# Layer 0 of a two-layer attention kernel: maxima and factors reach their rows by DMA through DRAM, with a new plan of the row tiles

**Profile.** How to read it: one execution, slowest core, us unless ns; L and a number is a source line. 1 busy time by engine, 2 the same in 40 slices (tenths; PEclk the granted TensorE clock), 3 DMA queues, 4 the chain that set the end, 5 groups by cost and what they waited for, 6 DMA issues and landing times.

```text
span 604.9 us, 7868 instructions; the slowest of 8 cores (600.6 to 604.9 us)
## 1 busy us (share of the span) xinstructions
PE 578.6 (96%) x2544; PEld 389.1 (64%) x2544; DVE 462.5 (76%) x764; ACT 463.5 (77%) x1001; POOL 415.2 (69%) x341
## 2 busy tenths in 40 slices
PE   7999999999989999999999999999998999999997
PEld 3667677677768777776777777687765534444433
DVE  2888986887797687659889766959868778888654
ACT  1887899999799999989999998866555625545662
POOL 4585999975388787668658656666677833856763
PEclk9999999999999999999999999999999979999999
DMA  8920000000000000000000000000000000000101
GB/s 217 314 90 1 0 1 1 1 0 2 0 1 1 2 1 2 0 1 1 1 1 2 0 2 0 1 0 2 0 1 1 0 1 1 2 18 17 36 18 52
DMA packets 5319, 11.92 MB, mean 20 GB/s; under 512 B 832, under 2 KB 1696, under 8 KB 4768
## 3 DMA queue, kind: packets, MB, share of 16 engines
q1 hardware_dynamic: 5280, 11.44, 6.1%
HBM read 9.34 MB, written 2.10 MB: 19 GB/s over the span
## 4 chain that ended last, share of the span: by engine, by line
PE 69%; DVE 18%; ACT 6%; issue 4%; DMA 2%; POOL 0%; SPq 0%; DVEq 0%; ACTq 0%
PE mx L689 11%; DVE negmax L1187 9%; PE acc_own L741 7%; PE acc_own L742 7%; PE acc_own L743 7%; PE rest L841 7%; PE st L721 7%; PE rest L759 4%; PE rest L760 3%; DVE p_hi L1222 3%; ACT mx L1016 2%; PE st L816 2%; PE acc_own L816 2%; PE rest L768 2%; DMA x_oth<-in_x 2%
## 5 line engine op out<-in xcount | busy, mean ns | idle before, releaser
L614 POOL TENSOR_TENSOR p_lo<-e_t,p_hi 128x512 fp32r<-128x512 f32 x214 | 279.6, 1324 | 115.9 <-DVE p_hi L1222 68.2
L1187 DVE TENSOR_REDUCE negmax<-mx 128x1 f32<-128x512 f32 (+1 forms) x350 | 240.2, 698 | 88.9 <-PE mx L689 83.7
L1051 ACT ACTIVATE e_t<-st 128x512 f32<-128x512 f32 x256 | 154.2, 604 | 32.3 <-PE st L721 31.5
L1016 ACT ACTIVATE mx<-mx,negmax 128x512 f32<-128x512 f32 (+1 forms) x222 | 152.1, 685 | 25.8 <-DVE negmax L1187 24.0
L689 PE MATMUL mx<-k_stack,q_stack 96*128 96x512 f32 x342 | 142.5, 431 | 12.1 <-ACT mx L1016 5.6
L623 POOL TENSOR_TENSOR s<-e 128x512 f32<-128x512 f32 x59 | 77.1, 1335 | 45.2 <-PE rest L847 44.2
L741 PE MATMUL acc_own<-p_hi,xt_hi 128*128 128x512 f32 x256 | 106.8, 417 | 1.0 <-DVE y L1245 0.6
L689 PEld LDWEIGHTS mx<-k_stack,q_stack 96*128 96x128 f32 x342 | 63.8, 190 | 62.5 <-ACT mx L1016 23.0
L721 PE MATMUL st<-q_stack,k_stack 98*128 98x512 f32 x256 | 102.3, 401 | 1.3 <-ACT e_t L1051 1.0
L742 PE MATMUL acc_own<-p_hi,xt_lo 128*128 128x512 f32 x256 | 100.9, 394 | 0.0
L743 PE MATMUL acc_own<-p_lo,xt_hi 128*128 128x512 f32 x256 | 100.6, 393 | 0.0
(11 more groups left out here) (165 smaller groups left out, 640.4 us busy)
## 6 DMA issues: line engine op xcount, KB each, us to landing
xt_raw<-in_xt SPq DMA_DIRECT2D x4, 1024.0 KB, 17.7
x_own<-in_x SPq DMA_DIRECT2D x4, 512.0 KB, 10.1
x_oth<-in_x SPq DMA_DIRECT2D x4, 512.0 KB, 11.2
out<-y SPq DMA_DIRECT2D x6, 256.0 KB, 2.4
out<-y SPq DMA_DIRECT2D x4, 128.0 KB, 2.0
w_vn_sb<-in_w_vn SPq DMA_DIRECT2D x1, 256.0 KB, 6.4
w_v_sb<-in_w_v SPq DMA_DIRECT2D x1, 256.0 KB, 14.5
w_all_sb<-in_w_all SPq DMA_DIRECT2D x1, 224.0 KB, 2.9
```

The source lines that it names most:

```text
L614: eng.tensor_tensor(p_lo[:, t % RING, :], e_t[:, t % RING, :], p_hi[:, t % RING, :].bitcast(F32), ALU.subtract).then_inc(lo_ok["pool"], 1)
L1016: eng.activation(row_bank(k), row_bank(k), ACT.Exp, bias=negmax[:, kind, s, c:c + 1], accum_out=lpart[:, kind, s, c:c + 1]).then_inc(rowsu ...
L1051: eng.activation(e_t[:, t % RING, :], st[:, t % 2, :], ACT.Exp).then_inc(exp_ok, 1)
L1187: eng.tensor_reduce(negmax[:, maxima_of(unit), s, c:c + 1], row_bank(k), AX.X if unit != NOWN else AX.XY, ALU.max, negate=True)\
```

**Timings so far.**

| what | before |
| --- | --- |
| median of 3 runs | 606.39 us (605.23 to 662.75) |
| the profiled execution | 606.83 us, span 604.9 us (core 1; all cores 600.6 to 604.9) |
| granted TensorE clock, all cores | 0.994 to 1.000 |
| busy: PE, PEld, DVE, ACT, POOL | 578.6, 389.1, 462.5, 463.5, 415.2 us |
| longest shares of the chain that ended last | PE 69%, DVE 18%, ACT 6%, issue 4%, DMA 2% |

**Computes.**

```python
# layer 0; x is (4, 256, 4096) after the reshape, D = 32
q = einsum('dc,bcn->bdn', q_weight, xf)
k = einsum('dc,bcn->bdn', k_weight, xf)
v = einsum('oc,bcn->bon', v_weight, xf)
attn = softmax(einsum('bdi,bdj->bij', q, k), axis=-1)
x = gamma * einsum('bcj,bij->bci', v, attn) + x
# layer 1, on the new x
f, g, h = wf @ x + bf, wg @ x + bg, wh @ x + bh
attn = softmax(einsum('bcq,bck->bqk', f, g), axis=-1)
x = (wv @ einsum('bck,bqk->bcq', h, attn) + bv) * gamma1 + x
```

**Modification.** For units 1 to 7 the two maximum columns, and for all units of layer 0 the column of the factor, are written to DRAM by a DMA with 4-byte elements, and read back by a second DMA as rows (the factor to all 128 partitions). The transposes on TensorE and ScalarE's copies of these are gone; gamma is multiplied in by VectorE's instruction that takes the sums. Row tiles may use a third bank (`aux`) in slots where no stage of the plan has it. The slots at which rows and stages run are shifted by 1 or 2, rows of a few slots are placed otherwise within their slot (`ROWS_IN`), and the split of tiles among the engines (`SPLITS`) is new: the high half is made by ScalarE in 95 slots (before 112) and by VectorE in 161 (before 143).

```diff
-EARLY = ((8, 0, 5, 3, 16, 31), (8, 6, 7, 7, 17, 25), (9, 0, 4, 7, 21, 31), (8, 5, 6, 7, 5, 18))
+EARLY = ((9, 0, 4, 7, 23, 31), (8, 5, 6, 7, 7, 16), (8, 0, 5, 3, 16, 29), (8, 6, 7, 7, 18, 23))
-OWN_AT, OTHER_AT, LAST_AT, LAST_STEPS = ((3, 5, 7, 19), (3, 0, 1, 9), (13, 13, 14, 23), (1, 1, 1, 1, 2, 3))
-OWN_ROWS, OTHER_ROWS, FACTOR_AT = ((11, 27), (7, 23), (16, 11))
+OWN_AT, OTHER_AT, LAST_AT, LAST_STEPS = ((3, 5, 7, 20), (5, 2, 1, 8), (13, 13, 15, 23), (1, 1, 1, 1, 2, 3))
+OWN_ROWS, OTHER_ROWS, FACTOR_AT = ((11, 26), (7, 22), (16, 11))
+AUX_CLEAR, AUX_FROM, AUX_UNTIL = ((3, 1), (4, 0), 48)
...
-    plan(layer + "tensor", last + 2, "turn_max", unit)
-    plan(layer + "act", last + 2, "put_max", unit)
+    if unit >= LAYER1:
+        plan(layer + "tensor", last + 2, "turn_max", unit)
+        plan(layer + "act", last + 2, "put_max", unit)
...
-        j = FACTOR_AT[0 if own else 1]
-        plan("tensor", SLOT[unit, j], "turn_factor", unit)
-        plan("act", SLOT[unit, j] + 1, "put_factor", unit)
...
+            allowed = (0, 1, 3) if aux_free(SLOT_OF_ROW[k]) else (0, 1)
+            at = (min(allowed, key=lambda bank: last.get(bank, -1)),)
...
+            def spread_max(unit):
+                kind, idx = kind_of(unit)
+                done = max_rows_by_dma(unit) - 1
+                if done:
+                    eng.wait_ge(max_put[kind], 16 * done)
+                eng.wait_ge(nm_step[kind], 4 * (idx + 1))
+                for s in range(SUB):
+                    eng.dma_start(m_rows[kind, :, s * P:(s + 1) * P].rearrange("r p -> p r"), nm_cols[:, kind, s, STACK:KROWS], allow_slow_non_contiguous=True)\
+                       .then_inc(max_saved[kind], 16)
+                eng.wait_ge(max_saved[kind], 16 * SUB * (done + 1))
+                eng.dma_start(qs[STACK:KROWS, at(unit)].bitcast(F32), m_rows[kind]).then_inc(max_put[kind], 16)
+
+            def spread_factor(unit):
+                kind, idx = kind_of(unit)
+                if idx:
+                    eng.wait_ge(r_ok[kind], 16 * idx)
+                eng.wait_ge(l_step[kind], 3 * (idx + 1))
+                eng.dma_start(l_row[kind].rearrange("(s p) -> p s", p=P), linv[:, kind, :], allow_slow_non_contiguous=True).then_inc(l_saved[kind], 16)
+                eng.wait_ge(l_saved[kind], 16 * (idx + 1))
+                if idx and kind:
+                    eng.wait_ge(gsum_ok, 2 * idx)
+                elif idx:
+                    eng.wait_ge(y_ok, CT * idx)
+                eng.dma_start(r_all[:, kind, :], l_row[kind:kind + 1].to_broadcast([P, QB])).then_inc(r_ok[kind], 16)
...
+            for unit in [unit for p in range(NOWN) for unit in (p, NOWN + p)]:
+                if unit:
+                    spread_max(unit)
+                spread_factor(unit)
...
-                if j == 0:
-                    eng.wait_ge(max_rows[kind], idx + 1)
+                if j == 0 and unit:
+                    eng.wait_ge(max_put[kind], 16 * max_rows_by_dma(unit))
+                elif j == 0:
+                    eng.wait_ge(max_rows[kind], 1)
...
-                        eng.tensor_tensor(y[:, c, :], acc_own[:, c, :], r_all[:, 0, :], ALU.mult).then_inc(y_ok, 1)
+                        eng.scalar_tensor_tensor(y[:, c, :], acc_own[:, c, :], gam[:, 0:1], r_all[:, 0, :], ALU.mult, ALU.mult).then_inc(y_ok, 1)
```

More of the change, by code:

```diff
@@ L57 @@
 XT_FROM, XT_FIRST = (3, 5)
-EARLY = ((8, 0, 5, 3, 16, 31), (8, 6, 7, 7, 17, 25), (9, 0, 4, 7, 21, 31), (8, 5, 6, 7, 5, 18))
+EARLY = ((9, 0, 4, 7, 23, 31), (8, 5, 6, 7, 7, 16), (8, 0, 5, 3, 16, 29), (8, 6, 7, 7, 18, 23))
 WROWS = ((0, 8), (7, 22), (23, 38))
-OWN_AT, OTHER_AT, LAST_AT, LAST_STEPS = ((3, 5, 7, 19), (3, 0, 1, 9), (13, 13, 14, 23), (1, 1, 1, 1, 2, 3))
-OWN_ROWS, OTHER_ROWS, FACTOR_AT = ((11, 27), (7, 23), (16, 11))
-TAIL_AT = ((0, 3, 5, 9), (0, 3, 4, 11))
+OWN_AT, OTHER_AT, LAST_AT, LAST_STEPS = ((3, 5, 7, 20), (5, 2, 1, 8), (13, 13, 15, 23), (1, 1, 1, 1, 2, 3))
+OWN_ROWS, OTHER_ROWS, FACTOR_AT = ((11, 26), (7, 22), (16, 11))
+TAIL_AT = ((0, 3, 5, 9), (1, 3, 4, 11))
+AUX_CLEAR, AUX_FROM, AUX_UNTIL = ((3, 1), (4, 0), 48)
 NW = KT // 2
@@ L289, with aux_free, place_rows, max_rows_by_act @@
 assert all((unit < LAYER1) == (k < ROWS0) for k, (unit, s, c) in enumerate(ROWS))
[L292 to L306, removed]
-            last[bank] = k
-    return before, last[2], last[3]
-BEFORE, LAST_ON_ACC, LAST_ON_AUX = rows_before()
-FIRST_ON_ACC = next(k for k in range(len(ROWS)) if 2 in banks_of(k))
+SLOT_OF_ROW = [None] * FIRST_ROWS + [t for t, rows in enumerate(ROWS_AT + WROWS_AT) for _ in rows]
+def aux_free(t):
+    stages = [todo("tensor", x) if x < NT else todo("wtensor", x - NT) for x in range(t - AUX_CLEAR[0], t + AUX_CLEAR[1] + 1)]
+    return SLOT[AUX_FROM] <= t < NT + AUX_UNTIL and not any(stages)
+def place_rows():
+    banks, before, last = [], [], {}
+    for k, (unit, s, c) in enumerate(ROWS):
+        if k < FIRST_ROWS:
+            at = (ROW_BANKS[k % len(ROW_BANKS)],)
+        elif unit == NOWN:
+            at = (0, 1) if k % 2 == 0 or k < FIRST_ROWS + MX_FIRST else (2, 3)
+        else:
+            allowed = (0, 1, 3) if aux_free(SLOT_OF_ROW[k]) else (0, 1)
+            at = (min(allowed, key=lambda bank: last.get(bank, -1)),)
+        banks.append(at)
+        before.append(max(last.get(bank, -1) for bank in at))
+        for bank in at:
+            last[bank] = k
+    return banks, before
+BANKS, BEFORE = place_rows()
+LAST_ON_ACC = max(k for k in range(len(ROWS)) if 2 in BANKS[k])
+LAST_ON_AUX = max(k for k in range(len(ROWS)) if BANKS[k] == (2, 3))
+FIRST_ON_ACC = next(k for k in range(len(ROWS)) if 2 in BANKS[k])
+def max_rows_by_act(unit):
+    kind, idx = kind_of(unit)
+    return sum(kind_of(u) <= (kind, idx) and kind_of(u)[0] == kind for u in [0] + list(range(LAYER1, AGAIN + 1)))
+def max_rows_by_dma(unit):
+    kind, idx = kind_of(unit)
+    return idx + kind
 def last_row(unit):
@@ L326 @@
 WAYS = {"a": ("act", "pool"), "b": ("act", "dve"), "c": ("dve", "pool"), "d": ("dve", "dve"), "w": ("whole", "whole")}
[L327 to L330, removed]
+SPLITS = ("dacaaacccbdcacacadcdaccacacaccccccaccacccadaccacdccddaabaccbacbc"
+          "ccaacaccccadcccdaccccacdabaaccaacadcccdcccbccccbcdacccaabcccaaaa"
+          "bacaccaccccaccacccacccaaccdccccbaccdacbcacccbcaacccdcccacccbaacc"
+          "caaccaacbcbccadcccadcbcacccaccabccccbbccccaacccacccdccaaaacababa")
+ROWS_IN = (".............................eg..g..........................e..."
+           "......g.....................................E..................."
+           "..g................GG..........................................."
+           "................................................................")
 HI, LO = zip(*(WAYS[way] for way in SPLITS))
@@ L407, in build @@
         x0n = sb("x0n", [XROWS, QB])
+        l_row = nc.dram_tensor("l_row", [2, QB], F32).ap()
+        m_rows = nc.dram_tensor("m_rows", [2, KROWS - STACK, QB], F32).ap()
         st, acc_own = psum("st", 2), psum("acc_own", 2)
@@ L415, in row_bank @@
         def row_bank(k):
-            first = banks_of(k)[0]
-            return banks[first] if len(banks_of(k)) == 1 else mx[:, :, :] if first == 0 else rest[:, :, :]
+            first = BANKS[k][0]
+            return banks[first] if len(BANKS[k]) == 1 else mx[:, :, :] if first == 0 else rest[:, :, :]
         def u_bank(m):
@@ L443, in build @@
         l_step = [sem("l_step0"), sem("l_step1")]
+        max_saved, max_put = [sem("max_saved0"), sem("max_saved1")], [sem("max_put0"), sem("max_put1")]
         max_psum, max_rows = [sem("max_psum0"), sem("max_psum1")], [sem("max_rows0"), sem("max_rows1")]
-        r_psum, r_ok = [sem("r_psum0"), sem("r_psum1")], [sem("r_ok0"), sem("r_ok1")]
+        l_saved, r_ok = [sem("l_saved0"), sem("l_saved1")], [sem("r_ok0"), sem("r_ok1")]
         st_psum, exp_ok, pv_done = sem("st_psum"), sem("exp_ok"), sem("pv_done")
@@ L668, in row_tile @@
                 before = BEFORE[k]
-                if before >= ROWS0:
+                if BANKS[k] == (3,) and k >= FIRST_ROWS:
+                    take_aux(rowsum_ok if k < ROWS0 else rowmax_ok, k + 1)
+                elif before >= ROWS0:
                     eng.wait_ge(rowmax_ok, before + 1)
@@ L697, in turn_max @@
                 else:
-                    take_aux(max_rows[kind], idx + 1)
+                    take_aux(max_rows[kind], max_rows_by_act(unit))
                 eng.wait_ge(nm_step[kind], 4 * (idx + 1))
@@ L703, in turn_max @@
                 mm.then_inc(max_psum[kind], 1)
[L705 to L712, removed]
             def scores(t):
@@ L802, in scores1 @@
                 if pair == 0 or w == SECOND:
-                    kind, idx = kind_of(AGAIN if w == SECOND else LAYER1 + i)
-                    eng.wait_ge(max_rows[kind], idx + 1)
+                    after = AGAIN if w == SECOND else LAYER1 + i
+                    eng.wait_ge(max_rows[kind_of(after)[0]], max_rows_by_act(after))
                 if w == 0:
@@ L906, in widen @@
```

(31 more changed lines are left out.)

**Effect.** Change in run time: +13.6%.

| what | before | after |
| --- | --- | --- |
| median | 607.02 us of 6 runs | 689.18 us of 6 runs (688.07 to 700.43) |
| ratio to before, 95% interval | | 1.1361 [1.1327, 1.1394] |
| profiled execution: span, slowest core | 604.9 us | 686.6 us (all cores 671.4 to 686.6) |
| granted TensorE clock, all cores | 0.994 to 1.000 | 0.937 to 0.949 |
| busy PE, DVE, ACT, POOL | 578.6, 462.5, 463.5, 415.2 us | 584.6, 477.5, 448.7, 417.2 us |

The account below looks back on a forecast made before the run. The prediction took TensorE to bound layer 0: 606.4 us, less 6.6 for removed transposes and 3 for a lighter ScalarE and a third bank, plus 1 for a stall, gave about 598 us, range 591 to 606.

Parts of the forecast that it names:

- TensorE bounds layer 0: Layer 0, 85 to 440 us: TensorE starts 219 score products, 1.62 us to a tile, and sets the time.
- what leaves its queue shortens the end: TensorE's queue in layer 0: removing 15 groups of four transposes shortens the end almost one for one, 6.6 us.
- a lighter ScalarE and a third bank give back 3 us: Layer 0, TensorE's waits for ScalarE ahead of row tiles (4.9 of 6.0 idle us) and in weight loads: about 3 us back.
- a chain of scatter and read back takes 5 to 6 us: Added DMA chains, scatter to DRAM and read back: 5 to 6 us each, from rows of 2.0 and 2.9 us a transfer.
- an own block has 7 slots of slack, 11 us: Maxima done 12 slots before an own block, scores 5 ahead: 7 slots of 1.62 us are enough for the chain.
- unit 4 about three slots: Start of unit 4, with about three slots of slack: the only one that may stall, once, 1 us.
- The rival that the prediction priced, on the slow side: Scatters of 4-byte elements take 10 us, seven starts stall about 3 us each, about 618 us; slower by over 2%: 0.05.
- The sum: Whole kernel: 606.4 - 6.6 (transposes) - 3 (ScalarE, third bank) + 1 (unit 4's stall) = about 598 us.
- 15 groups of 0.44 us: TensorE's queue in layer 0: seven transpose groups of maxima and eight of factors, 0.44 us each, 6.6 us saved.

**Why the prediction was wrong.**

The main cause of the measured time: 4-byte elements are written side by side into DRAM, and each such scatter is confirmed only after 10 to 32 us, the read back behind it after up to 15. TensorE waits for them at the starts of the blocks, 70.4 us in all on the slowest core. With the same plan and the same single elements of the maxima, but moved from SBUF to SBUF, and the factors by transposes, the kernel took 603.45 us; with all as in the change 689.18.

- That TensorE bounds layer 0, and that what leaves its queue shortens the end: right as far as it goes. With the transposes of the maxima gone and no wait in their place the kernel came to 0.9938 times the time before, 7 us below the same plan with them, where seven groups were priced at 3.1 us.
- That a lighter ScalarE and a third bank give back 3 us: the waits in front of row tiles fell by 3.0 us, but the plan alone, with transposes and copies kept, took 1.0054 times the time before. In it the transposes of the maxima wait 5.6 us for VectorE, before 0.9. The run without the transposes no longer has it.
- That a chain of scatter and read back takes 5 to 6 us, estimated from transfers of 2.0 and 2.9 us: **this step failed.** The chain measured 17 us from the first issue to the landing in its second instance on the slowest core (154.75 to 171.8 us) and 36 in the first (86.6 to 122.8). The transfers that the price came from move rows of 1 KB and more. The form mattered, not the bytes: beside an unchanged kernel a scatter of 1,024 packed elements took 9.3 to 18.1 us, one of 256 packed elements 7.4 to 17.3, one of 1,024 elements 512 bytes apart 3.2 to 5.5, and 4 KB in rows of 32 bytes 1.5.
- That an own block has 7 slots of slack, 11 us, and unit 4 about three slots: nearly right. On the slowest core PE ran dry 8.7 us after the second scatter was issued (154.75 to 163.5), and 4.6 us after the first (86.6 to 91.2). Chains of 5 to 6 us it would have covered; of chains of 17 to 36 us it covers only a part.
- The rival that the prediction priced, on the slow side, named the right mechanism, scatters of 10 instead of 2.5 us, and a time of 618 us, too small by 71. It left out that the chip's cores do this at the same moment. Of two neighbouring cores one is confirmed after the other: in the first chain a scatter took up to 32 us, and a core's read back took 8.9 us where the neighbour's scatter was under way and 2.2 where it wasn't. It also left out that the granted clock falls to 0.50 during such a wait (6 to 32 us here), so that TensorE restarts at half speed and stays there for 3 to 5 us.
- The sum had nothing for the factors, without a reason. Their late landing held no start, but they weren't free. With the factors alone by DMA the kernel took 1.0196 times the time before, about 9 us above the plan alone.

Where the 82 us lie. Against the kernel before (606.5 us), by ratios: the plan 3 us; the factors 9 more; the maxima 44 more; and when both go through DRAM, 27 us that neither has alone. For these 27 the traces show longer waits: TensorE waited 70.4 us for the rows of maxima on the slowest core, against 44.8 with the maxima alone through DRAM, and the read backs took up to 15 us with the factors' scatters beside them, 1.4 to 7.0 us without. The layout is shown as the cause for most of the maxima's share: with the maxima through DRAM and the factors not, putting the elements 512 bytes apart brought the ratio from 1.078 to 1.0231, which is 33 us of those 44. For the factors no run changed the layout alone.

**What to carry to other kernels.**

A DMA is priced by the nearest row of the same form, not of the same size: 1 KB as 256 neighbouring 4-byte writes took 5 to 12 times as long as 4 KB in rows of 32 bytes. Turning a column into a row through DRAM costs less with spaced elements (1.0231 times the time before), but that was still slower than the transposes (1.0054). Only moving single elements from SBUF to SBUF was faster (0.9938), and in each case the slack has to cover the chain as it is when all cores do it at once. Before a new wait takes the place of a cheap instruction, compare the slack with the worst landing, since a miss at one start (6 to 32 us here) eats about all or more of what 15 groups of 0.44 us can give.

**What the runs showed of the hardware that wasn't expected.**

- With packed 4-byte writes to DRAM the DMA engines go idle while the transfer is still unconfirmed: no DMA activity for 7.7 us before the scatter's confirmation at 107.7 us, and for 10.8 us before the read back's at 122.8.
- The neighbours 0-1, 2-3, 4-5 and 6-7 take turns: 8.2 and 17.3 us for the same scatter of 512 elements on cores 0 and 1. Why writes of two cores hold each other up is open, and so is what one costs while the neighbour is quiet.
- ScalarE and VectorE stopped, mostly together, with the products that they read already done, only in runs with packed scatters (up to 10.8 us a core, both engines added, with direct maxima and the factors through DRAM; none on any core in four kernels without such scatters). The timeline of ScalarE, then of VectorE, on core 5 of the run with direct maxima and the factors through DRAM:

```profile
155.53 0.19 ACT L1067 ACTIVATION_READ_ACCUMULATOR mx<-mx,negmax 128x1 f32 x1
159.77 0.60 ACT L1092 ACTIVATE e_t<-st 128x512 f32<-128x512 f32 x1 [4.05 <-remote]
```

```profile
155.54 0.69 DVE L1283 TENSOR_TENSOR p_lo<-e_t,p_hi 128x512 fp32r<-128x512 f32 x1
159.78 0.69 DVE L1237 TENSOR_REDUCE negmax<-mx 128x1 f32<-128x512 f32 x1 [3.55 <-remote]
```

  Both go on at 159.8 us, after 4.05 and 3.55 us. "Runtime: NRT & Kernel Launch" of the Trainium skill (instruction fetch mechanics) says that the sequencers fetch their instructions through DMA queues of their own. The traces list such transfers, and they are slower beside packed scatters. Queue 14 on core 5 from 150 to 154 us of this run, and on core 5 from 130 to 145 us of the run with direct maxima and no transfer through DRAM (packets, MB, share of 16 engines):

```profile
q14 instruction: 2, 0.02, 10.3%
```

```profile
q14 instruction: 2, 0.02, 0.3%
```

  That is 3.3 us for each transfer of 8 KB against 0.4 us. But the two of this run ended by 156.0 us, and both engines stood for 3.8 us more, so that held-up fetches cause the stops is not shown.
